# Gate stage of a graph network: one-hot rows written tile by tile as 64 words of 16 bits

**Profile.** How to read it: one execution, slowest core, us unless ns; L and a number is a source line. 1 busy time by engine, 2 the same in 40 slices (tenths; PEclk the granted TensorE clock), 3 DMA queues, 4 the chain that set the end, 5 groups by cost and what they waited for, 6 DMA issues and landing times. The chain is left out here.

```text
span 5901.7 us, 186815 instructions
## 1 busy us (share of the span) xinstructions
PE 4341.8 (74%) x79576; PEld 3596.8 (61%) x79576; DVE 3808.3 (65%) x7925; ACT 2251.9 (38%) x7746; POOL 2677.0 (45%) x2702
## 2 busy tenths in 40 slices
PE   7999983056665699759975998599847746778887
PEld 4555541045554588648864887488735744777786
DVE  6888874089997577557755776577667436545244
ACT  3333330056664355435543555255510425100310
POOL 2777777666664366426651665166620420000000
PEclk7666665579998799879986999699968878888897
DMA  9322223177774444234423442343345425000000
GB/s 346 75 73 73 71 68 74 32 180 193 200 200 124 139 150 150 71 120 150 150 90 110 148 149 103 103 149 147 112 55 178 175 75 185 3 9 3 5 4 10
DMA packets 488184, 656.80 MB, mean 111 GB/s; under 512 B 316480, under 2 KB 370372, under 8 KB 484117
## 3 DMA queue, kind: packets, MB, share of 16 engines
q1 hardware_dynamic: 450965, 595.00, 32.3%
q0 software_dynamic: 33856, 48.44, 3.4%
q10 hardware_dynamic: 2496, 0.98, 0.1%
HBM read 464.16 MB, written 180.09 MB: 109 GB/s over the span
## 5 line engine op out<-in xcount | busy, mean ns | idle before, releaser
L1684 ACT ACTIVATE sb_at_val<-banks,sb_at_prob 128x49 f32<-128x49 f32 x3800 | 773.5, 325 | 504.1 <-PE banks L1622 490.7
L299 POOL DMA_INDIRECT edges<-sb_bk_rec,sb_bk_pos x782 | 784.1, 1003 | 325.0 <-issue 234.7
L1723 DVE TENSOR_REDUCE sb_at_tops<-banks 128x1 f32<-128x512 f32 x1000 | 625.7, 658 | 351.8 <-PE banks L1602 329.7
L1536 POOL TENSOR_TENSOR sb_at_key<-sb_at_key,sb_at_attr 128x400 f32<-128x400 f32 (+1 forms) x400 | 370.9, 928 | 708.1 <-ACT sb_at_key L1668 616.9
L1578 PE MATMUL banks<-sb_near,sb_at_hotT_d 128*128 128x49 bf16 x11100 | 612.5, 184 | 72.5 <-DVE sb_at_key L1705 45.7
L1580 PE MATMUL banks<-sb_queryp,sb_at_hotT_s 128*128 128x49 bf16 x11400 | 628.2, 185 | 15.9 <-issue 15.8
L1578 PEld LDWEIGHTS banks<-sb_near,sb_at_hotT_d 128*128 128x128 fp8e4 x11100 | 563.9, 96 | 78.7 <-issue 70.6
L1580 PEld LDWEIGHTS banks<-sb_queryp,sb_at_hotT_s 128*128 128x128 fp8e4 x11400 | 561.6, 96 | 18.1 <-issue 18.1
L1599 PE MATMUL banks<-sb_at_hotT_s,sb_off 128*128 128x512 fp8e4 x1000 | 374.1, 374 | 111.9 <-DVE sb_at_tops L1723 111.1
L1543 POOL TENSOR_TENSOR sb_at_val<-sb_at_val 128x490 f32<-128x490 f32 (+1 forms) x400 | 387.1, 968 | 66.0 <-ACT sb_at_val L1684 64.8
L1545 POOL TENSOR_TENSOR sb_at_val<-sb_at_val 128x490 f32<-128x490 f32 (+1 forms) x400 | 386.2, 965 | 31.3
(11 more groups left out here) (692 smaller groups left out, 10196.4 us busy)
## 6 DMA issues: line engine op xcount, KB each, us to landing
sb_at_attr<-attr SPq DMA_DIRECT2D x100, 760.0 KB, 7.3
sb_at_hotT_s<-rows_src_t SPq DMA_DIRECT2D x100, 608.0 KB, 4.0
sb_at_hot_s<-rows_src SPq DMA_DIRECT2D x100, 608.0 KB, 8.7
sb_at_hotT_d<-rows_dst_t SPq DMA_DIRECT2D x100, 592.0 KB, 5.4
edges<-sb_pad SPq DMA_DIRECT2D x95, 460.0 KB
sb_gt_rec<-edges SPq DMA_DIRECT2D x25, 1748.0 KB
sb_we_hotT<-rows_dst_t SPq DMA_DIRECT2D x52, 592.0 KB, 5.9
attr<-sb_gt_rec SPq DMA_DIRECT2D x25, 760.0 KB, 13.0
```

The source lines that it names most:

```text
L299: pool.indirect_dma_start(list1, bass.IndirectOffsetOnAxis(pos[:, t:t + 1], 0), rec[:, k, j, :], None).then_inc(sent[k], 16)
L1684: ins = act.mul(val[:, v % VB, j, 0, :], ps[:, 5, H1 * j:H1 * j + H1], prob[:, i % 2, k:k + 1])
L1723: dve.tensor_reduce(tops[:, i % 2, g:g + 1], ps[:, 3 + x % 2, 0:P * len(RG[g])], AX, ALU.max).then_inc(s_top, 1)
```

**Old kernel.**

| what | before |
|---|---|
| median of 3 runs (lowest to highest) | 5896.9 us (5894.16 to 5904.17) |
| profiled execution: its time, its span | 5903.37 us, 5901.7 us |
| VectorE busy, of the span | 3808.3 us (65%), 7925 instructions |
| TensorE matmuls busy, of the span | 4341.8 us (74%) |
| mean granted TensorE clock | 0.819 |

**Task.**

```python
gate = jax.nn.silu(edge_attr @ F1W + F1b) @ F2W + F2b
ei = emb[atom_z[src]]
ej = emb[atom_z[dst]]
gate = gate + (ei * (ej @ adapt)).sum(-1, keepdims=True)
...
msg = gate * h[dst] * (cw * mj)[:, None]
agg = jax.ops.segment_sum(msg, src, num_segments=N)
```

**Modification.** A row of 128 fp8 places is now written as 64 words of 16 bits. Per block, four further VectorE instructions work out for each edge the half of its place (`half`) and the word that holds fp8 1.0 in the low or the high byte (`word`: 0x38 or 0x3800). Then one `tensor_scalar` per tile compares a line of 0 to 63 (`pair`, int16, made once by GpSimd) with `half` and multiplies by `word`; both are read per partition. One instruction for 5 to 12 tiles becomes 5 to 12 instructions. The bytes written are those of before.

```diff
-    ls, ld = m.sb("gt_ls", [P, 2, KT]), m.sb("gt_ld", [P, 2, KT])
+    loc, odd = m.sb("gt_loc", [P, 2, KT], I32), m.sb("gt_odd", [P, 2, KT], I32)
+    half, word = m.sb("gt_half", [P, 2, 2, KT]), m.sb("gt_word", [P, 2, 2, KT])
+    pair = m.sb("gt_pair", [P, P // 2], I16)
...
+            pool.iota(pair[:], [[1, P // 2]], base=0, channel_multiplier=0, allow_small_or_imprecise_dtypes=True).then_inc(s_pair, 1)
...
-                dve.tensor_scalar(ls[:, at, :], rec[:, i % HB, :, R_SRC], -float(P * i), None, ALU.add).then_inc(s_at, 1)
-                dve.tensor_tensor(ld[:, at, :], rec[:, i % HB, :, R_DST], starts, ALU.subtract).then_inc(s_at, 1)
+                dve.tensor_scalar(loc[:, 0, :], rec[:, i % HB, :, R_SRC], -float(P * i), None, ALU.add).then_inc(s_at, 1)
+                dve.tensor_tensor(loc[:, 1, :], rec[:, i % HB, :, R_DST], starts, ALU.subtract).then_inc(s_at, 1)
...
+                link(dve.tensor_scalar(odd[:], loc[:], 1, None, ALU.bitwise_and))
+                link(dve.tensor_scalar(word[:, at], odd[:], float(0x3800 - 0x38), float(0x38), ALU.mult, ALU.add))
+                link(dve.tensor_scalar(loc[:], loc[:], 1, None, ALU.arith_shift_right))
+                link(dve.tensor_copy(half[:, at], loc[:]))
...
-                to, loc = (hot_s, ls) if side == "s" else (hot_d, ld)
-                dve.tensor_tensor(to[:, i % HB, a:b, :], along(c["iota"][:], b - a), bc(loc[:, i % 2, a:b], P), ALU.is_equal,
-                                  saturate=False).then_inc(s_hot, 1)
+                to, v = (hot_s, 0) if side == "s" else (hot_d, 1)
+                for k in range(a, b):
+                    ins = dve.tensor_scalar(to[:, i % HB, k, :].bitcast(I16), pair[:], half[:, i % 2, v, k:k + 1],
+                                            word[:, i % 2, v, k:k + 1], ALU.is_equal, ALU.mult)
+                ins.then_inc(s_hot, 1)
```

More of the change, by code:

```diff
@@ L1202, in gate_edges @@
     names = ["near", "at", "hot", "turned", "copied", "rows", "emb", "prod", "msg", "rest", "split2", "sum", "added",
-             "link", "second", "back"]
+             "link", "second", "back", "pair"]
     with stage(nc, "gate", *names, *[f"rec{k}" for k in range(HB)], *[f"outh{k}" for k in range(HB)], "outt0", "outt1",
@@ L1206, in gate_edges @@
             block, s_near, s_at, s_hot, s_turned, s_copied, s_rows, s_emb, s_prod, s_msg, s_rest, s_split2, s_sum,
-            s_added, s_link, s_second, s_back, *dmas):
+            s_added, s_link, s_second, s_back, s_pair, *dmas):
         s_rec, s_outh, s_outt, s_outa, s_far = dmas[0:3], dmas[3:6], dmas[6:8], dmas[8:11], dmas[11:15]
@@ L1423, in _ @@
             link(dve.memset(gate[:], 1.0))
+            dve.wait_ge(s_pair, 1)
             at_nodes(0)
```

**Estimate beforehand.** VectorE was taken to bound the gate's stage. Tiles 90 us above those removed, lost overlap 18 and set-up 28 make 136 us; less 25 us swallowed by idle time, 5897 + 111 = 6008 us, range 5945 to 6065.

**Effect.** Change in run time: +2.8%.

| kernel | median us (lowest to highest) | ratio to before, 95% interval |
|---|---|---|
| before, same chip | 5903.75 (5891.09 to 5916.33, 8 runs) | 1 |
| changed | 6068.84 (6059.16 to 6076.16, 8 runs) | 1.0281 [1.0268, 1.0295] |

The changed kernel is slower by 165.1 us. The forecast was 6008 us (5945 to 6065): the right direction, but 61 us too low, and the time lies just above the range. The first message of the gate's stage comes at 1229.0 us in the trace of before and at 1229.6 us in that of after, the last at 1869.0 and at 2028.9 us: the stretch grew from 640.0 to 799.3 us, by 159.3 us, and the span by 160.9 us. Nearly all of the difference arises in this stage.

The account below looks back on a forecast made before the run.

Parts of the forecast that it names:

- VectorE bounds the stage, so what it gains or loses moves the end: Gate's stage: VectorE is busy 573.4 of 630 us, 91%, so nearly all it gains or loses should move the end.
- A tile instruction with two per-partition operands starts every 0.21 us: New VectorE instruction per tile in the gate's stage: 0.137 us fixed, 0.060 for the second operand, 0.017 for 64 columns.
- 1875 x 0.21 = 394 us for the tiles: All new tile instructions on VectorE in the gate's stage: 394 us, 90 us more than the 303.8 us removed.
- 111 us in all: Net slowdown of the gate's stage: VectorE gets 136 us more, of which about 25 us vanish in its idle time.
- The prediction's own warning: Gate's stage: if GpSimd held up many short instructions, or int16 output ran slower than bf16, time lies above 6050 us.
- The set-up instructions, 28 us: Four linked VectorE instructions per block in the gate's stage, estimated at 0.28 us each, add 28 us.
- 18 us for lost overlap: VectorE, gate's stage: the removed long instructions overlapped their successors by some 0.1 us each; losing that adds 18 us.
- Of VectorE's idle time 25 us would be swallowed: Gate's stage: of VectorE's 57 us idle, about 25 us would absorb part of its added work.
- The rival, that per-partition operands are fetched behind the instruction ahead: VectorE tile instructions issue every 0.12 us, rows take 225 us, time about 5864 us; faster by over 0.2%: chance 0.13.

**Why the prediction missed the size.**

The main cause of the slowdown: VectorE bounds this stage, and 1875 short instructions, one per tile, cost it more than the 200 long ones did. With the long instructions merely cut up by tile, without words, the kernel took 6037.13 us against 5899.6 us, 137.5 us more (GpSimd's hold-up, told next, included), out of the 165.1 us that the whole change cost. Some 55 us of the 165.1 us are there because GpSimd, which splits the messages of each step with two instructions, holds up VectorE's short instructions more than its long ones: with the splits reduced to one element, the kernels before and after the change lay 110 us apart. The forecast had no term for this.

- *VectorE bounds the stage, so what it gains or loses moves the end* (573.4 of 630 us busy): right. Its busy time rose by 189.8 us, its idle time fell by 29.8 us, and the stretch from first to last message grew by 159.3 us.
- *A tile instruction with two per-partition operands starts every 0.21 us* (0.137 us fixed, 0.060 us for the second operand, 0.017 us of columns): right where GpSimd is idle, 0.207 us. The price of an operand was confirmed: with 128 f32 places and one such operand an instruction started every 0.199 us, with a second every 0.256 us, and the kernel took 101.1 us more.
- *1875 x 0.21 = 394 us for the tiles*: here it failed, since the sum had no term for GpSimd's work. The price came from stretches in which GpSimd did no splits, while in the stage it splits messages just as VectorE begins the next piece. A tile took 0.271 us of VectorE's busy time there, and 0.217 us with the splits cut to one element: 1875 x 0.054 = 101 us of hold-up. 288 tile instructions started during a split, and each ended just after it, at 571 to 682 ns instead of 290. Other terms took part of that back, and the splits' whole cost was 112 us of time in the changed kernel against 53 us in the kernel before. The page "SBUF — State Buffer" of the Trainium skill, section "Who interferes with whom", says that a VectorE instruction in a mode that uses two ports (`tensor_scalar` can enter one) or with two SBUF inputs contends with GpSimd for a shared pair of ports, and that of the first kind and GpSimd whichever issues first holds the pair for its whole length while the other fully blocks. The trace agrees for a tile instruction that starts during a split, but not for a split that starts during a short tile instruction: neither is lengthened. The hold-up is shown; that ports are its reason, and in which mode these instructions run, no run here shows.
- *111 us in all*: the two kernels without splits lay 110 us apart, which is close to the 111 us of the forecast, but in part by luck. The sum took the new instructions without GpSimd's hold-up and the removed ones, 303.8 us, with it: without splits those took 280.0 us.
- *The prediction's own warning*, that GpSimd might hold up many short instructions, stood outside the range's reasoning, at "above 6050 us", without a term. The rows for it were there in the trace of the kernel before, where GpSimd's first split of 294 columns took 1817 ns on average beside the long instructions and the second 726 ns, and where adding the dots took 491 ns at 240 columns:

```profile
L1262 POOL TENSOR_TENSOR sb_gt_msg<-sb_gt_msg 128x294 f32<-128x294 f32 x72 | 130.8, 1817 | 93.5 <-DVE sb_gt_msg L1409 92.9
L1264 POOL TENSOR_TENSOR sb_gt_msg<-sb_gt_msg 128x294 f32<-128x294 f32 x72 | 52.2, 726 | 5.6
...
L1405 DVE TENSOR_TENSOR sb_gt_gate<-sb_gt_rec,sb_gt_dots 128x240 f32<-128x240 f32 x95 | 46.7, 491 | 3.3
```

That showed the two engines in each other's way. In the changed kernel the splits took 0.63 and 0.66 us on average, and it is VectorE that waits.
- *The set-up instructions, 28 us*: right, 28.1 us of busy time and 25 us of the kernel's when added alone to the kernel before. The price of 0.28 us each was right only on average: the first took 514 ns, the others 200 to 213 ns.
- *18 us for lost overlap*: about right. The tiles were priced from start to start, the removed instructions by their busy time, and the last tile instruction of a piece runs on for 0.08 us after the next has started (it ends at 1510.17, the next starts at 1510.09): 200 x 0.08 = 16 us of busy time.
- *Adding the dots* had no term. It got cheaper, 408 instead of 491 ns at 240 columns, since GpSimd's splits are over by then, and gave about 20 us back (75.2 instead of 95.1 us of busy time in all). *Of VectorE's idle time 25 us would be swallowed*: it was 29.8 us.
- *The rival, that per-partition operands are fetched behind the instruction ahead* and one starts every 0.12 us: false, by 0.207 us.

The words themselves gained nothing: 64 words with two operands start every 0.207 us, 128 f32 places with one operand every 0.199 us. From 128 f32 places with two operands (0.256 us) to 64 words with two, 0.049 us were saved, no more than the 0.057 us that the second operand and its multiplication cost, and the set-up came on top. How much of the 57 ns is the operand and how much the multiplication was not separated in an experiment of its own; before the change, single-column instructions had taken 153, 214 and 270 ns with none, one and two such operands.

**What to carry to other kernels.**

Price a short VectorE instruction by the distance between two starts in a row of like ones, in a stretch where GpSimd is as busy as where it will run: here a tile took 0.217 us of busy time with GpSimd's splits reduced to one element and 0.271 us beside them, of which the 64 columns are an estimated 0.02 us (3200 int16 columns took 1.05 us). Cutting an instruction of 12 tiles into 12 pays only if each saves more than its fixed part; here the long one took 1748 ns for twelve tiles, 0.146 us each; a trick that halves the columns but needs another per-partition operand gives that back. In this stage, where VectorE is the bound and GpSimd has slack, long VectorE instructions let GpSimd do more of the waiting; with short ones VectorE waits. Price removed and added instructions in the same surroundings: one price with GpSimd's work and one without it make a sum that fits neither kernel.

**What the runs showed of the hardware that was not expected.**

A GpSimd `tensor_tensor` on one element per partition took 193 ns beside short VectorE instructions and up to 1.64 us when it started inside a VectorE instruction with two SBUF inputs; it ended with that one. The other way round, VectorE's 290 ns instruction stretched to 576 ns and ended with GpSimd's split of 0.60 us. Against a short VectorE instruction already under way the split did not wait: 49 first splits of 245 columns began while a tile instruction ran, typically 0.16 us after its start, and took 599 ns in the middle case, as with VectorE idle (599 ns in three cases), and the tile instruction kept its 291 to 294 ns.

A split cost VectorE less than its length: 112 us over 350 splits is 0.32 us each, about half of their 0.63 to 0.66 us. The trace shows why. In the middle case the held instruction starts 0.07 us after the split and ends 0.035 us after it, at 0.63 us instead of 0.29, so that it loses 0.34 us.

In the Trainium skill the page "VectorE: DVE Perf Modes", section "The TRN2 errata — SBUF-src ops pay a fixed extra latency per instruction", says that many small tiles pay an extra latency once per tile, a large one once. These runs agree, though the operation differs between the two: the same rows made in one instruction for twelve took 0.146 us per tile without the splits, and one by one 0.199 us in a stretch without them.
